# Cross-attention with the values product on plain floats in two column halves, and scores as three 64-row products in two row halves

### What is the reference?

```python
q = layernorm(x) @ Wq.T;  k, v = split(context @ Wkv.T)     # heads of 64
sim = einsum('bhid,bhjd->bhij', q, k) * 64 ** -0.5          # 512 x 1024 for each head
attn = softmax(where(mask, sim, -max))
out = einsum('bhij,bhjd->bhid', attn, v)
x = x + out @ Wout.T + b_out
x = x + feed_forward(layernorm(x))                          # ternary weights, gelu, two layer norms
```

### What was edited?

The transposed probabilities are copied out of PSUM whole, chunk 0 by ScalarE and chunk 1 by VectorE, into one plain float buffer, and the values stay plain floats. A chunk is then one matmul with 64 stationary columns: chunk 0 of a slot writes PSUM partitions 0 to 63, chunk 1 partitions 64 to 127. The keys are kept as a high and a low buffer; each head's first 512 keys lie in one half of the partitions and the other 512 in the other half. To get them there, each pair's key weights are stored as three blocks of 64 columns (head 0, head 1, head 0), half as many again as before. The scores are three products (high x high, high x low, low x high), each as two matmuls of 64 rows.

```diff
-        k_st = sb("k_stack", [P, QUAD, NKV], F32R)
+        k_hi, k_lo = (sb(f"k_{x}", [P, QUAD, 512], F32R) for x in ("hi", "lo"))
         v_raw = sb("v_raw", [P, KC, QUAD, DH])
-        v_st = sb("v_stack", [P, QUAD, KC, 2, DH], F32R)
+        v_now = sb("v_now", [P, QUAD, KC, DH])
         probs = sb("probs", [P, 2 * QT, NKV])
-        pt_hi, pt_lo = (sb(f"pt_{x}", [P, 4, NQ], F32R) for x in ("hi", "lo"))
+        pt = sb("pt", [P, 4, NQ])
...
                 if kind == "k":
                     pair, h = m // 2, m % 2
-                    cols = slice(pair * P, (pair + 1) * P)
+                    first = pair * 3 * DH + h * DH
+                    cols = slice(first, first + P)
...
             def transpose_chunk(i, dn, g, j, r):
-                c = KC * g + 2 * j + r
-                wait(pe, t_lo, i, 32, 32 * dn + c - 1)
+                wait(pe, taken[r], i, SLOTS, SLOTS * dn + QT * g + j)
...
-                for part in (q_hi, q_lo):
-                    for h in range(NH):
-                        last = pe.matmul(s_ps[:, s % 2, h], part[:, g, qs], k_st[:, g, h * 512:(h + 1) * 512],
-                                         start=part is q_hi, stop=part is q_lo)
+                low, high = 2 * (g // 2) + g % 2, 2 * (g // 2) + 1 - g % 2
+                for q, k in ((q_hi, k_hi), (q_hi, k_lo), (q_lo, k_hi)):
+                    first, final = k is k_hi and q is q_hi, q is q_lo
+                    pe.matmul(s_ps[:, s % 2, low % 2], q[0:DH, g, qs], k[0:DH, low], start=first, stop=final)
+                    last = pe.matmul(s_ps[:, s % 2, high % 2], q[DH:P, g, qs], k[DH:P, high], start=first, stop=final)
                 last.then_inc(scored, 1)
...
-                    lhsT = v_st[:, g, 2 * j + r].rearrange("p t d -> p (t d)")
-                    pe.matmul(pv_ps[:], lhsT, pt_hi[:, c % 4], start=c % KC == 0, stop=False)
-                    pe.matmul(pv_ps[:], lhsT, pt_lo[:, c % 4], start=False, stop=c % KC == KC - 1).then_inc(pv, 1)
+                    last = pe.matmul(pv_ps[r * DH:(r + 1) * DH], v_now[:, g, 2 * j + r], pt[:, c % 4],
+                                     start=j == 0, stop=j == QT - 1)
+                last.then_inc(pv, 1)
...
-            def chunk_hi(i, dn, g, j, r):
-                c = KC * g + 2 * j + r
+            def take_chunk(i, dn, g, j):
+                c = KC * g + 2 * j
                 wait(act, turned, i, 32, 32 * dn + c + 1)
-                wait(act, pv, i, 32, 32 * dn + c - 3)
-                act.activation(pt_hi[:, c % 4], t_ps[:, r], ACT.Copy).then_inc(t_hi, 1)
+                wait(act, pv, i, SLOTS, SLOTS * dn + QT * g + j - 1)
+                act.activation(pt[:, c % 4], t_ps[:, 0], ACT.Copy).then_inc(taken[0], 1)
...
-            def chunk_lo(i, dn, g, j, r):
-                c = KC * g + 2 * j + r
-                wait(dve, t_hi, i, 32, 32 * dn + c + 1)
-                dve.tensor_tensor(pt_lo[:, c % 4], t_ps[:, r], pt_hi[:, c % 4].bitcast(F32),
-                                  ALU.subtract).then_inc(t_lo, 1)
+            def take_chunk(i, dn, g, j):
+                c = KC * g + 2 * j + 1
+                wait(dve, turned, i, 32, 32 * dn + c + 1)
+                wait(dve, pv, i, SLOTS, SLOTS * dn + QT * g + j - 1)
+                dve.tensor_copy(pt[:, c % 4], t_ps[:, 1]).then_inc(taken[1], 1)
...
+    def quads_of_keys(w):
+        w = w.reshape(QUADS, PAIR, 2, DH, DC, P)[:, :, [0, 1, 0]]
+        return np.ascontiguousarray(w.transpose(0, 5, 4, 1, 2, 3)).reshape(QUADS, P, DC * WK_COLS)
```

More of the change, by code:

```diff
@@ L72 @@
 RAW = 4
+WK_COLS = PAIR * 3 * DH
+RAW_COLS = DC * WK_COLS
 def valid(i, dn):
@@ L276, in attention_stage @@
         sem = lambda name: ctx.enter_context(nc.semaphore(name))
-        raw = sb("raw", [P, RAW, 512])
+        raw = sb("raw", [P, RAW, RAW_COLS])
         ctx_hi, ctx_lo = (sb(f"ctx_{x}", [P, NH * DC, 512], F32R) for x in ("hi", "lo"))
@@ L280, in attention_stage @@
         wq_hi, wq_lo = (sb(f"wq_{x}", [P, DC, QUAD * DH], F32R) for x in ("hi", "lo"))
-        wk_hi, wk_lo = (sb(f"wk_{x}", [P, DC, QUAD * DH], F32R) for x in ("hi", "lo"))
+        wk_hi, wk_lo = (sb(f"wk_{x}", [P, DC, WK_COLS], F32R) for x in ("hi", "lo"))
         wv_hi, wv_lo = (sb(f"wv_{x}", [P, DC, QUAD * DH], F32R) for x in ("hi", "lo"))
@@ L312, in attention_stage @@
         loaded = {j: sem(f"loaded_{j[0]}{j[2]}") for j in LOADS}
-        split = {k: sem(f"split_{k}") for k in PIECES}
+        split = {k: sem(f"split_{k}") for k in PIECES if k != "vs"}
         unit = {k: sem(f"unit_{k}") for k in PER_QUAD}
@@ L316, in attention_stage @@
         done = {k: sem(f"done_{k}") for k in PER_QUAD}
-        k_lo_a = sem("k_lo_a")
         scored, masked, exped = sem("scored"), sem("masked"), sem("exped")
         inverted, normed = sem("inverted"), sem("normed")
-        turned, t_hi, t_lo = sem("turned"), sem("t_hi"), sem("t_lo")
+        turned, taken = sem("turned"), [sem("taken_act"), sem("taken_dve")]
+        v_copied = sem("v_copied")
         pv = sem("pv")
@@ L376, in load @@
                 free_buffer(i, p)
-                n, dst = i + dn, raw[:, p % RAW]
+                n, dst = i + dn, raw[:, p % RAW, 0:DC * WK_COLS if kind == "wk" else 512]
                 arrived = loaded[LOADS[p]]
@@ L465, in operands @@
             if kind == "vs":
-                return v_raw[:, :, m], v_st[:, m, :, 0], v_st[:, m, :, 1]
+                return v_raw[:, :, m], v_now[:, m], None
             if kind == "us":
                 return u_raw[:, m], u_hi[:, m], u_lo[:, m]
-            src = raw[:, LOADS.index(job) % RAW]
+            src = raw[:, LOADS.index(job) % RAW, 0:DC * WK_COLS if kind == "wk" else 512]
             if kind == "ctx":
@@ L491, in before_split @@
                         wait(pool, done["v"], i, 4, 4 * dn + 4)
-                    wait(pool, pv, i, 32, 32 * (dn - 1) + KC * (m + 1))
+                    wait(pool, pv, i, SLOTS, SLOTS * (dn - 1) + QT * (m + 1))
                     return
@@ L516, in body @@
                         stand_alone(pool, passed_pool)
-                        pool.tensor_scalar(hi, src, 1.0, 1.0, ALU.mult, ALU.mult).then_inc(split[kind], 1)
-                    for kind, dn, m in jobs if not is_first(i) else ():
+                        pool.tensor_scalar(hi, src, 1.0, 1.0, ALU.mult, ALU.mult)\
+                            .then_inc(v_copied if kind == "vs" else split[kind], 1)
+                    for kind, dn, m in [j for j in jobs if j[0] != "vs"] if not is_first(i) else ():
                         src, hi, lo = operands((kind, dn, m))
@@ L620, in values @@
                     if not turns:
-                        wait(pe, t_lo, i, 32, 32 * dn + c + 1)
+                        wait(pe, taken[r], i, SLOTS, SLOTS * dn + QT * g + j + 1)
                     if j == 0 and r == 0:
                         wait(pe, u_ready, i, 4, 4 * dn + g)
-                        wait(pe, split["vs"], i, 8, 2 * (4 * dn + g + 1))
-                    lhsT = v_st[:, g, 2 * j + r].rearrange("p t d -> p (t d)")
-                    pe.matmul(pv_ps[:], lhsT, pt_hi[:, c % 4], start=c % KC == 0, stop=False)
-                    pe.matmul(pv_ps[:], lhsT, pt_lo[:, c % 4], start=False, stop=c % KC == KC - 1).then_inc(pv, 1)
+                        wait(pe, v_copied, i, QUAD, QUAD * dn + g + 1)
+                    last = pe.matmul(pv_ps[r * DH:(r + 1) * DH], v_now[:, g, 2 * j + r], pt[:, c % 4],
+                                     start=j == 0, stop=j == QT - 1)
+                last.then_inc(pv, 1)
             def ready(i, kind, dn, m):
@@ L683, in evacuate @@
                 elif kind == "k":
[L684 to L687, removed]
+                    act.activation(k_hi[:, m], m_ps[:], ACT.Copy).then_inc(unit_hi["k"], 1)
                 elif kind == "q":
@@ L694, in evacuate @@
                     if m == 0:
-                        wait(act, split["vs"], i, 8, 8 * dn)
+                        wait(act, v_copied, i, QUAD, QUAD * dn)
                     act.activation(v_raw[:, 2 * m:2 * m + 2].rearrange("p c h d -> p c (h d)"),
                                    m_ps[:].rearrange("p (c n) -> p c n", c=2), ACT.Copy).then_inc(done["v"], 1)
-            def chunk_hi(i, dn, g, j, r):
-                c = KC * g + 2 * j + r
+            def take_chunk(i, dn, g, j):
+                c = KC * g + 2 * j
                 wait(act, turned, i, 32, 32 * dn + c + 1)
-                wait(act, pv, i, 32, 32 * dn + c - 3)
-                act.activation(pt_hi[:, c % 4], t_ps[:, r], ACT.Copy).then_inc(t_hi, 1)
+                wait(act, pv, i, SLOTS, SLOTS * dn + QT * g + j - 1)
+                act.activation(pt[:, c % 4], t_ps[:, 0], ACT.Copy).then_inc(taken[0], 1)
             def body(i):
@@ L708, in body @@
                     if ju == QT - 1 and valid(i, du):
-                        wait(act, pv, i, 32, 32 * du + KC * (gu + 1))
+                        wait(act, pv, i, SLOTS, SLOTS * du + QT * (gu + 1))
```

(12 more changed lines are left out.)

### What did one profiled run look like?

The page is one execution under the profiler, slowest core; times in us unless marked ns, Lnnn a source line. Parts: engine busy times, 40 slices in busy tenths (PEclk is TensorE's granted clock), DMA queues, the critical chain, the costliest instruction groups (busy, mean ns, idle before and its releaser), DMA issues. The chain is left out here.

```text
span 2284.2 us, 47615 instructions
## 1 busy us (share of the span) xinstructions
PE 2190.3 (96%) x12892; PEld 1840.5 (81%) x12892; DVE 1886.0 (83%) x3692; ACT 1599.2 (70%) x2831; POOL 1789.0 (78%) x1809
## 2 busy tenths in 40 slices
PE   3899999999999999999999999999999999995998
PEld 2688888888888888888888888888888888874787
DVE  5688888888888888888888888888888888876997
ACT  2577777777777777777777777777777777763665
POOL 2788888888888888888888888888888888754786
PEclk8899999999999999999999999999999999996999
DMA  4233333333333333333333233333333333201110
GB/s 152 86 98 110 109 91 98 110 98 87 97 110 100 105 110 97 110 101 93 104 108 93 85 106 110 95 110 104 102 110 96 92 110 105 80 19 55 39 46 29
DMA packets 126213, 214.79 MB, mean 94 GB/s; under 512 B 17218, under 2 KB 42562, under 8 KB 125924
## 3 DMA queue, kind: packets, MB, share of 16 engines
q1 hardware_dynamic: 126132, 214.25, 32.0%
q0 software_dynamic: 48, 0.13, 0.1%
HBM read 116.80 MB, written 30.41 MB: 64 GB/s over the span
## 5 line engine op out<-in xcount | busy, mean ns | idle before, releaser
L763 DVE TENSOR_TENSOR pt_lo<-t_ps,pt_hi 128x512 fp32r<-128x512 f32 x1024 | 695.1, 683 | 138.8 <-ACT pt_hi L703 123.6
L540 POOL TENSOR_SCALAR probs<-probs,rinv 128x1024 f32<-128x1024 f32 x512 | 576.6, 1126 | 209.5 <-DVE rinv L805 209.4
L703 ACT ACTIVATE pt_hi<-t_ps 128x512 fp32r<-128x512 f32 x1024 | 607.4, 597 | 96.3 <-PE t_ps L598 91.8
L727 ACT ACTIVATE probs<-s_ps,low 128x1024 f32<-128x1024 f32 x512 | 570.5, 1114 | 94.1 <-PE t_ps L598 94.0
L598 PE MATMUL t_ps<-ident,probs 128*128 128x128 f32 x4096 | 618.8, 274 | 17.9 <-POOL probs L540 14.3
L798 DVE CUSTOM_DVE_ANT_0 s_ps<-s_ps,mask_bias 128x1024 f32<-128x1024 f32 x512 | 626.1, 1223 | 9.6 <-PE s_ps L613 9.4
L598 PEld LDWEIGHTS t_ps<-ident,probs 128*128 128x128 f32 x4096 | 493.7, 141 | 158.2 <-DVE pt_lo L763 32.0
L626 PE MATMUL pv_ps<-pt_hi,v_stack 128*128 128x512 f32 x1024 | 448.3, 438 | 0.1
L627 PE MATMUL pv_ps<-pt_lo,v_stack 128*128 128x512 f32 x1024 | 403.2, 394 | 0.0
L613 PE MATMUL s_ps<-k_stack,q_hi 128*128 128x512 f32 x1024 | 364.5, 437 | 0.0
L613 PE MATMUL s_ps<-k_stack,q_lo 128*128 128x512 f32 x1024 | 322.0, 396 | 0.0
(11 more groups left out here) (145 smaller groups left out, 3999.6 us busy)
## 6 DMA issues: line engine op xcount, KB each, us to landing
raw<-in_ctxT SPq DMA_DIRECT2D x128, 256.0 KB, 3.5
q_hi<-q_pair_hi SPq DMA_DIRECT2D x256, 128.0 KB, 3.2
q_lo<-q_pair_lo SPq DMA_DIRECT2D x256, 128.0 KB, 2.6
raw<-xn_scratch SPq DMA_DIRECT2D x64, 256.0 KB, 3.7
y_sb<-y_scratch SPq DMA_DIRECT2D x32, 512.0 KB, 4.1
y_scratch<-y_sb SPq DMA_DIRECT2D x32, 512.0 KB, 2.7
raw<-in_wq SPq DMA_DIRECT2D x32, 256.0 KB, 2.6
raw<-in_wk SPq DMA_DIRECT2D x32, 256.0 KB, 4.4
```

The lines of the kernel that those rows point to most:

```text
L540: pool.tensor_scalar(tile, tile, rinv[:, t:t + 1], 1.0, ALU.mult, ALU.mult).then_inc(normed, 1)
L703: act.activation(pt_hi[:, c % 4], t_ps[:, r], ACT.Copy).then_inc(t_hi, 1)
L727: act.activation(probs[:, t % (2 * QT)], s_ps[:, t % 2], ACT.Exp, bias=low[:, t:t + 1], scale=-1.0, accum_out=rowsum[:, t:t + 1]).then_inc ...
L763: dve.tensor_tensor(pt_lo[:, c % 4], t_ps[:, r], pt_hi[:, c % 4].bitcast(F32), ALU.subtract).then_inc(t_lo, 1)
```

### How long did it take before?

| | |
|---|---|
| measured time, median | 2281.41 us |
| span of the profiled execution | 2284.2 us |
| TensorE matmul busy | 2190.3 us (96%), 12892 records |
| TensorE weight load busy | 1840.5 us (81%) |
| VectorE busy | 1886.0 us (83%) |
| GpSimd busy | 1789.0 us (78%) |
| ScalarE busy | 1599.2 us (70%) |

### Did it help?

Slower: a run takes 6.8% more time than it did.

The changed kernel takes 2435.39 us (median of 4 runs, 2435.0 to 2435.84) against 2281.24 us before (2280.41 to 2281.44, 4 runs). The ratio is 1.0677, 95% interval 1.0662 to 1.0692: slower by 154 us, 0.30 us for each of the 512 slots.

A forecast was written before the change was run, and what follows sets the result against it. TensorE was taken as the bound. Per slot, -0.23 us (scores), +0.37 (values) and +0.08 (switches) gave +0.22, times 512 +113 us, less some us of key evacuation: 2390 us, range 2140 to 2560.

The forecast's parts named there:

- step 1: Values product, plain floats in column halves: only the middle two of four records overlap, 1.38 us, 0.37 us more than before.
- step 2: Four switches of the array's cut within a slot: 0.02 us each, 0.08 us together, at most 0.16 us for one.

### Why was the prediction right in its time and wrong in two of its terms?

**The main cause.** The kernel got 154 us slower because TensorE, which bounds it, now changes the shape in which its array is used (full, row halves, full, column halves, full) four times in every slot, at about 0.17 us each. With the same matmuls ordered so that there are six changes of shape it took 2610.4 us, with four 2435.4 us, with three (and one copy of VectorE moved ahead of its mask addition, so that TensorE need not wait for it) 2368.0 us: 0.171 us for each change added and 0.132 us for the one removed. Widening the values to the full array, still on plain floats, made all extra time at their edges vanish from the trace: from the last transpose to the second matmul behind the values it took 1.95 us, which is 0.109 + 4 x 0.43 + 0.118. The clock was not it: TensorE's granted clock is 1.00 between 200 and 2000 us in both kernels and in every variant of them.

**What the change saves on the array is little.** A slot is the work on one query tile of one head, with one projection unit in thirteen of sixteen. Paces are 0.231 us for a full matmul of the rounded type, 0.43 us for a record of plain floats, 0.109 us for a transpose. Three score pairs in place of four matmuls save 0.23 us. For the values, two plain pairs of records take 0.86 us and four rounded matmuls 0.93 us: 0.07 us. Array time without changes of shape would be 8 x 0.109 + 3 x 0.231 + 2 x 0.43 = 2.43 us in a slot; the slot with the first unit step's excess (0.10 us) takes 3.12 us. The 0.70 us between them is four changes of shape, 0.17 us each. Less the 0.23 + 0.07 us saved, that is +0.40 us; the starts show +0.38 us (the kernel before has 0.02 us over its array time), which is 195 us over 512 slots.

**Why 154 and not 195.** Before, TensorE had small waits left, in slots without a unit above all: there the values took 1.23 us on average in place of 1.02 us. With 0.01 us each in the scores and the transposes this is 0.065 us a slot, 33 us, and it is gone after (the values in such slots take 1.01 us). The three slots in sixteen without a unit have a cheaper last boundary as well (0.15 in place of 0.20 us). The prediction put the work taken from VectorE and ScalarE at nothing. That it shortened these waits is likely: with the values alone changed, which takes away VectorE's subtraction for the low part, they are gone, while with the scores alone changed 0.045 us a slot is left and the profile puts 13.0 us of waits between 200 and 2000 us, 52 of them, down to that subtraction. It isn't separated here from TensorE's own slower pace in both kernels.

**Right:** TensorE sets the pace (but for waits of 0.065 us a slot before); plain floats are two records at about twice the time per column (0.43 us against 0.23 us, 1.86 times); row halves start 3 ns apart and save one matmul in four. The direction (slower) and the time (2390 us forecast with 2140 to 2560, measured 2435) held.

**Wrong, step 1: the overlap of the column halves.** The prediction let the engine start a plain matmul's two records in program order, first half then second half, so that only the middle two overlap: 3 x 0.46 = 1.38 us. In the trace the four records start at 0, 7, 480 and 487 ns and the group is through in 1.01 us: they run as two full pairs. Unoverlapped on the full width they start 0.43 us apart, and the four take 1.72 us; that each pair is one record of each half is inferred from this, since the profile doesn't name the half. The term was +0.37 us and should have been -0.07 us (with the time at the group's edges counted among the changes of shape).

**Wrong, step 2: the changes of shape.** The prediction took 0.02 us each, 0.08 us in all, well under a bound of 0.16 us that it had itself read off (a record outlasts its spacing by that much: 0.39 against 0.23 us). They cost 0.17 us each, 0.70 us in all: the bound was about the price. The Trainium skill, page "TensorEngine Tiling (Array Packing)", section "Key Properties", says that changing the tiling mode, not just the tile, drains TensorE; this case agrees, with 0.13 to 0.17 us for a change. The trace shows two parts, of like size. First, at all four changes the next group's first load and first matmul start 0.09 us later than the pace of the group before (202 - 109, 322 - 231, 203 - 109 and 523 - 429 ns). Without a change that load, where it waits for no other engine, starts 2 to 4 ns after the start of the last matmul of the old shape; at a change it starts only 2 to 3 ns ahead of the first matmul of the new one. Then the first steps inside the new group are 0.05 to 0.10 us longer (334 against 231 ns in the scores, 165 against 109 in the transposes, 480 against 429 in the values, 223 against 118 in the unit). Together these are 0.69 us. That the second part is the load, which is no longer hidden behind the old group, is likely but no run separates it.

The two errors, -0.44 and +0.62 us a slot, nearly cancelled, and the waits that went (0.065 us) took off a good part of the rest: +0.22 us a slot was forecast, +0.30 us measured. So the good time, and the direction too, are largely luck. With step 1 alone put right the forecast would have been a kernel of about 2170 us, faster than before.

### What carries over to other kernels?

Using row or column halves pays only for a run of matmuls long enough to earn back two changes of shape, here about 0.35 us for a pair of boundaries, against 0.23 us saved by the scores and 0.07 us by the values. Put groups of one shape side by side, and when reordering for that, move the evacuations of the other engines with them: the new order alone took 2460.0 us, and with VectorE's copy ahead of its mask addition 2368.0 us. Plain floats in two overlapping column halves take nearly the array time of a high and low split with full stationary blocks (0.86 against 0.93 us), so they free the other engines and not TensorE; where TensorE is the bound, that buys little. A saving on TensorE and a price on it must both be measured before they are added: here each was wrong by more than the sum.

### What was not expected of the hardware?

- A plain-float matmul of 512 columns is two records of 0.43 us. Two such matmuls in the two column halves run as two pairs of records, their starts 7 ns apart; row halves start 3 ns apart. The Trainium skill, page "TensorE: Matmul & The Clock Gate", section "Measured speedup vs the span model", gives about 4 ns for each tile; the row halves agree, the column halves on plain floats are somewhat above.
- At a change of shape the load of the next stationary operand doesn't go ahead: it starts 0.20 us after the last transpose, together with the first matmul of the new shape. Without a change, and with nothing else to wait for, it starts 2 to 4 ns after the start of the last matmul.
- Between a transpose and a full-width rounded matmul it starts after 0.03 us and the next follows after 0.32 us: 109 + 231 ns in all, so a change of type costs nothing beyond a few ns.
- Inside the column halves the second pair of records starts 480 ns after the first, not 429 as on the full width, so a little of the boundary's price lies inside the group.
